# A pipelined transformer kernel: the first iterations written out by engine, and a new order in the loop and the end

### What is the reference?

```python
def _favor_phi(x, omega):
    x = x * D_HEAD ** (-0.25)
    u = jnp.einsum('bhsd,dm->bhsm', x, omega)
    nrm = 0.5 * jnp.sum(x * x, axis=-1, keepdims=True)
    phi = jnp.concatenate([jnp.exp(u - nrm), jnp.exp(-u - nrm)], axis=-1)
    return phi * M_FEAT ** (-0.5)

def _causal_linear_attention(Qp, Kp, V):      # chunks of 128 tokens
    ...
    scores = jnp.where(mask, jnp.einsum('bhcim,bhcjm->bhcij', Qc, Kc), 0.0)
    num = jnp.einsum('bhcij,bhcjd->bhcid', scores, Vc) + jnp.einsum('bhcim,bhcmd->bhcid', Qc, kv_pre)
    den = scores.sum(-1) + jnp.einsum('bhcim,bhcm->bhci', Qc, ks_pre)
    return (num / (den[..., None] + ATT_EPS)).reshape(b, h, s, d)

for l in range(6):                            # attention stack
    q, k, v = (proj(W[l], b[l]) for W, b in ((Wq, bq), (Wk, bk), (Wv, bv)))
    a = _causal_linear_attention(_favor_phi(q, omega[l]), _favor_phi(k, omega[l]), v)
    ...
    a = jnp.einsum('bsd,de->bse', a, Wo[l]) + bo[l]
    h1 = _layer_norm(out + a, g1[l], be1[l])
    y = jax.nn.relu(jnp.einsum('bsd,df->bsf', h1, W1[l]) + bf1[l])
    out = _layer_norm(h1 + jnp.einsum('bsf,fd->bsd', y, W2[l]) + bf2[l], g2[l], be2[l])

for blk in range(3):                          # feed-forward stack
    y = _qlora_linear(h, ...first of the block...)
    y = gelu(_layernorm(y, ln_gamma[blk], ln_beta[blk]))
    h = _qlora_linear(y, ...second of the block...) + h

x = x + _layernorm(attention_stack(_layernorm(x)))
x = x + _layernorm(feed_forward_stack(_layernorm(x)))
```

### What was edited?

Iterations -1 to 2 leave the loop and become one list `begin()` for each engine, with its own order and its own PSUM banks (BEGIN); the loop runs for it = 3 to 18 and has no conditions. In the loop `attend_chunks` now stands first, for task `it - 1`, instead of last for task `it`, the turned attention comes before the query projection, and VectorE spreads the four state additions of a task over two iterations in another way (one in its own, three in the next). The warming matmuls of the first iterations are placed anew; `keep_warm_beside` goes. On VectorE the statistics, variances and normalisations of the four input blocks become separate calls. In `end()` each engine's calls are put in another order, with other banks.

```diff
@@ -39,27 +39,36 @@
 L0, L1, L2, L3, P0, P1, O0, O1 = range(TASKS - 2 * NBLK, TASKS)
 INPUTS = range(-NBLK, 0)
 LAST = 19
-ITERATIONS = range(-1, LAST)
-
-
-STEADY = [("KT", 0, (7,)), ("HT", 2, (6,)), ("SC", 0, (0, 1, 2, 3)), ("XD", 3, (6,)), ("W1b", 2, (5,)),
-          ("T", 1, (4,)), ("W1a", 2, (7,)), ("VP", -1, (6,)), ("QP", -1, (5,)), ("AT", 1, (4,)), ("KP", -1, (7,)),
...
+ITERATIONS = range(3, LAST)
+
+
+STEADY = [("AVM", 1, (4, 5)), ("HT", 2, (6,)), ("KT", 0, (7,)), ("SC", 0, (0, 1, 2, 3)), ("XD", 3, (6,)),
+          ("W1b", 2, (5,)), ("T", 1, (4,)), ("W1a", 2, (7,)), ("VP", -1, (6,)), ("AT", 1, (4,)), ("QP", -1, (5,)),
+          ("KP", -1, (7,)), ("W2", 2, (6,)), ("WO", 1, (4,)), ("KV", 0, (5,)), ("LQK", -1, (0, 1, 2, 3))]
+BEGIN = [("XD", -4, (7,)), ("KP", 0, (5,)), ("QP", 0, (6,)), ("VP", 0, (7,)), ("LQK", 0, (0, 1, 2, 3)),
+         ("XD", -3, (4,)), ("KT", 0, (6,)), ("SC", 0, (0, 1, 2, 3)), ("KP", 1, (5,)), ("QP", 1, (4,)),
+         ("VP", 1, (7,)), ("KV", 0, (6,)), ("LQK", 1, (0, 1, 2, 3)), ("AVM", 0, (4, 5)), ("XD", -2, (6,)),
...
@@ -122,6 +131,8 @@
 
     if step == "LQK" and t in PREFIX:
         return BANKS[step][KEYS_BANK:]
+    if (step, t) in BEGIN_BANKS:
+        return BEGIN_BANKS[step, t]
     return END_BANKS[step, t] if (step, t) in END_BANKS else BANKS[step]
 
...
-                def keep_warm_beside(n, bank):
-
-
-                    for _ in range(n):
-                        nc.tensor.matmul(P[:, bank, TOK:TOK + CH], IDN[:, :], IDN[:, :], start=False, stop=False,
-                                         skip_group_check=True)
-
...
+                def keep_warm_later(n):
+
+                    pe.wait_ge(col_ready, 1)
+                    keep_warm(n, WARM_LATER)
...
+                def begin():
+                    keep_warm(4)
+                    x_by_feature(-4)
+                    logit_tables()
+                    feature_tables()
+                    project(0, "KP", D)
+                    project(0, "QP", 0)
+                    values(0)
+                    project_low(0, "KP", D)
+                    project_low(0, "QP", 0)
+                    keep_warm_later(4)
+                    keep_warm(3, WARM_LATER)
+                    logits(0)
+                    keep_warm(3, WARM_LATER)
+                    x_by_feature(-3)
+                    keys_by_token(0)
+                    scores(0)
+                    project(1, "KP", D)
+                    project(1, "QP", 0)
+                    project_low(1, "KP", D)
+                    project_low(1, "QP", 0)
+                    values(1)
+                    key_values(0)
+                    logits(1)
+                    attend_chunks(0)
+                    x_by_feature(-2)
+                    keys_by_token(1)
+                    attend_state(0)
+                    scores(1)
+                    values(2)
+                    attention_by_token(0)
+                    project(2, "QP", 0)
+                    project_low(2, "QP", 0)
+                    project(2, "KP", D)
+                    attention_by_feature(0)
+                    project_low(2, "KP", D)
+                    key_values(1)
+                    out_projection(0)
+                    logits(2)
+                    attend_chunks(1)
+                    keys_by_token(2)
+                    h1_by_feature(0)
+                    attend_state(1)
+                    scores(2)
+                    x_by_feature(-1)
+                    first_product(0, "W1b", (2, 3))
+                    attention_by_token(1)
+                    first_product_low(0, "W1b", (2, 3))
+                    first_product(0, "W1a", (0, 1))
+                    first_product_low(0, "W1a", (0, 1))
+                    project(3, "KP", D)
+                    project(3, "QP", 0)
+                    project_low(3, "KP", D)
+                    attention_by_feature(1)
+                    key_values(2)
+                    project_low(3, "QP", 0)
+                    values(3)
+                    out_projection(1)
+                    second_product(0, "W1b", (2, 3))
+                    second_product(0, "W1a", (0, 1))
+                    logits(3)
+
                 def layers(it):
...
+                    attend_chunks(it - 1)
+                    h1_by_feature(it - 2)
+                    keys_by_token(it)
+                    attend_state(it - 1)
+                    scores(it)
+                    x_by_feature(it - 3)
+                    first_product(it - 2, "W1b", (2, 3))
+                    first_product_low(it - 2, "W1b", (2, 3))
+                    attention_by_token(it - 1)
+                    first_product(it - 2, "W1a", (0, 1))
+                    first_product_low(it - 2, "W1a", (0, 1))
+                    values(it + 1)
+                    attention_by_feature(it - 1)
+                    project(it + 1, "QP", 0)
+                    project_low(it + 1, "QP", 0)
+                    project(it + 1, "KP", D)
+                    project_low(it + 1, "KP", D)
+                    second_product(it - 2, "W1b", (2, 3))
+                    out_projection(it - 1)
+                    key_values(it)
+                    logits(it + 1)
+                    second_product(it - 2, "W1a", (0, 1))
...
+                    keys_by_token(O1)
                     attention_by_token(O0)
                     key_values(O1)
                     attention_by_feature(O0)
                     bank_free(0, 1)
+                    add_row(L_1[0], QB[:, 0, :], 0)
                     out_projection(O0)
                     attend_chunks(O1)
                     attend_state(O1)
-                    add_row(L_1[0], QB[:, 0, :], 0)
                     attention_by_token(O1)
                     h1_by_feature(O0)
+                    attention_by_feature(O1)
+                    first_product(O0, "W1b", (2, 3))
+                    first_product(O0, "W1a", (0, 1))
+                    out_projection(O1)
...
+                def begin():
+                    weights_qk(0)
+                    x_hi(-4)
+                    x_exact(-4)
+                    lines_squares(0, "KP", 1)
+                    lines_squares(0, "QP", 0)
+                    phi_q_of_parity(0, 0)
+                    phi_k(0)
+                    phi_q_of_parity(0, 1).then_inc(q_read, 1)
+                    x_hi(-3)
+                    x_exact(-3)
+                    keys_by_token(0)
+                    lines_squares(1, "KP", 1)
+                    lines_squares(1, "QP", 0)
+                    phi_k(1)
+                    phi_q_of_parity(1, 1)
+                    phi_q_of_parity(1, 0).then_inc(q_read, 1)
+                    x_hi(-2)
+                    x_exact(-2)
+                    attn_copy(0)
+                    weights_1(0)
+                    keys_by_token(1)
+                    lines_squares(2, "QP", 0)
+                    attention_features(0)
+                    lines_squares(2, "KP", 1)
+                    phi_k(2)
+                    phi_q_of_parity(2, 0)
+                    phi_q_of_parity(2, 1).then_inc(q_read, 1)
+                    keys_by_token(2)
+                    h1_hi(0)
+                    h1_exact(0)
+                    attn_copy(1)
+                    x_hi(-1)
+                    x_exact(-1)
+                    hidden_layer(0, "W1b", (2, 3))
+                    hidden_layer(0, "W1a", (0, 1))
+                    attention_features(1)
+                    weights_qk(1)
+                    lines_squares(3, "QP", 0)
+                    lines_squares(3, "KP", 1)
+                    weights_1(1)
+
                 def layers(it):
...
+                    phi_k(it)
+                    phi_q_of_parity(it, 0)
+                    phi_q_of_parity(it, 1).then_inc(q_read, 1)
+                    h1_hi(it - 2)
+                    h1_exact(it - 2)
+                    attn_copy(it - 1)
+                    keys_by_token(it)
+                    x_hi(it - 3)
+                    x_exact(it - 3)
+                    hidden_layer(it - 2, "W1b", (2, 3))
+                    hidden_layer(it - 2, "W1a", (0, 1))
+                    attention_features(it - 1)
+                    lines_squares(it + 1, "QP", 0)
+                    lines_squares(it + 1, "KP", 1)
...
+                def first_statistics(p):
+                    dve.wait_ge(x_in[p], 16)
+                    both_chunks(NST[:, p], XI[:, p]).then_inc(n_stats, 1)
+
+                def first_variance(p):
+                    dve.wait_ge(n_stats, p + 1)
+                    nc.vector.tensor_scalar(NVE[:, p, :], NST[:, p, :, SQUARES], 1.0 / D, LN_EPS, ALU.mult, ALU.add) \
                         .then_inc(n_var, 1)
 
-                def normalise(n, dst, src):
-
-                    dve.wait_ge(n_rstd, n + 1)
+                def first_normalise(p):
+
+                    dve.wait_ge(n_rstd, p + 1)
                     for s in range(CPT):
```

(166 more changed lines are left out.)

312 lines of the change are left out of this document (66 added, 246 removed), and 5 rows, old and new, of the table BEGIN.

### Where does the old version spend its time?

One profiled execution on the slowest core, in us unless ns is written; L12 is line 12 of the kernel. 1 busy time (PEld: TensorE's weight loads), 2 busy tenths in 40 slices (PEclk: granted clock), 3 DMA queues, 4 the chain that ended last, 5 costly groups with the idle time before them and its releaser, 6 DMA issues.

```text
span 317.7 us, 15331 instructions; the slowest of 8 cores (315.1 to 317.7 us)
## 1 busy us (share of the span) xinstructions
PE 300.8 (95%) x6483; PEld 257.9 (81%) x6483; DVE 243.2 (77%) x615; ACT 214.3 (67%) x463; POOL 163.1 (51%) x225
## 2 busy tenths in 40 slices
PE   7998999999999999999999999999999999799993
PEld 7876988888988888888888888888888777678882
DVE  4789688688788788788788778778898759837765
ACT  2566876876876877876877876787865776453440
POOL 3514556553756553756553765563855352034432
PEclk9999999999999999999999999999999999989999
DMA  7331011021001021011022011022000000000000
GB/s 116 122 101 66 11 52 38 2 71 61 12 22 37 3 70 64 8 53 38 2 70 67 5 54 38 2 70 70 3 2 5 2 2 3 4 2 0 0 2 33
DMA packets 4630, 10.99 MB, mean 35 GB/s; under 512 B 652, under 2 KB 2004, under 8 KB 4564
## 3 DMA queue, kind: packets, MB, share of 16 engines
q1 hardware_dynamic: 4032, 9.66, 9.6%
q10 hardware_dynamic: 532, 0.37, 1.1%
HBM read 9.76 MB, written 0.26 MB: 32 GB/s over the span
## 4 chain that ended last, share of the span: by engine, by line
PE 85%; DVE 6%; issue 4%; ACT 3%; POOL 1%; POOLq 0%; DVEq 0%; ACTq 0%
PE banks L707 13%; PE banks L534 8%; PE banks L624 7%; PE banks L687 7%; PE banks L632 7%; PE banks L555 6%; PE banks L641 6%; PE banks L571 5%; PE banks L601 4%; PE banks L659 4%; PE banks L588 4%; PE banks L694 3%; PE banks L650 3%; PE banks L510 2%; PE banks L606 2%
## 5 line engine op out<-in xcount | busy, mean ns | idle before, releaser
L1412 DVE TENSOR_TENSOR scores_masked<-banks,causal 128x1024 f32<-128x1024 f32 x44 | 53.7, 1224 | 6.8 <-PE banks L534 4.9
L707 PE MATMUL banks<-w_ffn,ff_feat 128*128 128x128 f32 x352 | 49.6, 286 | 0.7 <-ACT ff_feat L1165 0.7
L707 PEld LDWEIGHTS banks<-w_ffn,ff_feat 128*128 128x128 f32 x352 | 42.3, 191 | 8.7 <-issue 7.6
L1883 POOL TENSOR_TENSOR ln_rstd<-ln_var_eps,minus_half 128x2 f32<-128x2 f32 x22 | 16.9, 769 | 52.6 <-DVE ln_var_eps L1445 52.4
L1081 ACT ACTIVATE lines_squares<-banks,b_qk 128x256 f32<-128x256 f32 x92 | 36.3, 475 | 5.2 <-PE banks L606 4.8
L1165 ACT ACTIVATE ff_feat<-banks,tables_by_feature 128x256 f32<-128x256 f32 x88 | 36.7, 475 | 4.5 <-PE banks L694 3.7
L1887 POOL TENSOR_TENSOR ln_rstd<-ln_var_eps,minus_half 128x2 f32<-128x2 f32 x22 | 21.6, 982 | 34.0 <-DVE ln_var_eps L1456 33.9
L1103 ACT ACTIVATE phi_k<-banks 128x512 f32<-128x512 f32 x24 | 14.4, 598 | 25.7 <-PE banks L624 25.7
L534 PE MATMUL banks<-phi_q_by_parity,phi_k 32*64 32x128 f32 x1408 | 28.0, 279 | 1.0 <-issue 1.0
L1509 DVE TENSOR_TENSOR state<-state,kv_of_own_head 128x128 f32<-128x128 f32 x90 | 27.1, 301 | 2.2
L1095 ACT ACTIVATE phi_q_by_parity<-banks,other_head_bias 128x512 f32<-128x512 f32 x44 | 27.7, 686 | 0.0
(11 more groups left out here) (159 smaller groups left out, 771.2 us busy)
## 6 DMA issues: line engine op xcount, KB each, us to landing
w_ffn<-packed_w_ffn SPq DMA_DIRECT2D x6, 512.0 KB, 4.2
layer_rows<-packed_layer_rows SPq DMA_DIRECT2D x5, 512.0 KB, 3.7
w_attn<-packed_w_attn SPq DMA_DIRECT2D x5, 256.0 KB, 2.6
x_in_tok<-x SPq DMA_DIRECT2D x4, 128.0 KB, 6.2
q_int<-packed_q_int SPq DMA_DIRECT2D x1, 384.0 KB, 3.0
lora_a<-packed_lora_a SPq DMA_DIRECT2D x1, 384.0 KB, 3.3
q_bias_rows<-packed_q_bias SPq DMA_DIRECT2D x1, 384.0 KB, 3.4
layer_rows<-packed_layer_rows SPq DMA_DIRECT2D x1, 320.0 KB, 8.1
```

The lines of the kernel that those rows point to most:

```text
L707: ins = nc.tensor.matmul(chunks("W2", t)[:, s, :], Y[:, t % 2, f, CH * s:CH * s + CH], WD[:, l, f, :], start=(first and s == 0 and f == ti ...
L1412: nc.vector.tensor_tensor(SM[:, 2 * pair:2 * pair + 2].rearrange("p g f s a i -> p (g f s a) i"), P[:, 2 * pair:2 * pair + 2, :].rearrange ...
```

### How long did it take before?

| | before |
|---|---|
| median of 3 runs | 319.25 us (319.19 to 320.79) |
| profiled execution's own time | 319.46 us |
| its span on the slowest core | 317.7 us |
| TensorE busy | 300.8 us (95%) |
| VectorE busy | 243.2 us (77%) |
| ScalarE busy | 214.3 us (67%) |
| GpSimd busy | 163.1 us (51%) |
| the chain that ended last | TensorE 85%, VectorE 6%, issue 4%, ScalarE 3%, GpSimd 1% |

### Faster or slower?

New time over old: 0.9959, so close to no change.

| | before | after |
|---|---|---|
| median, 20 runs each | 320.29 us (318.86 at best) | 319.0 us (318.16 to 320.14) |
| ratio of the times | 1 | 0.9959, 95% interval 0.9942 to 0.9976 |
| span of the slowest core in the profiled execution | 317.7 us | 317.8 us |
| mean span of the eight cores | 316.66 us | 316.06 us |

The kernel is faster by 0.4%, about 1.3 us; 3.5 us had been forecast. Executions in which the cores of one die ran at a lower clock are left out of the ratios; one experiment had too few others for a ratio.

A forecast was written before the change was run, and what follows sets the result against it. The prediction took the loop to be bound by TensorE, busy 41.79 of 42 us. From 319.25 us it took 2 (start), 0.8 (end waits) and 0.7 (clock), giving 315.75 us; predicted 315.8 us, range 313.0 to 318.6 us.

The forecast's parts named there:

- The new start: Start, iteration 0: of 2.9 us in warming calls and waits for ScalarE, 2 us were expected back.
- Six warming calls leave the first iteration: Start: calls of 0.83 and 0.94 us between real work in iteration 0 move ahead of the first scores, where TensorE waited.
- VectorE gets the work in the order in which TensorE asks.: Start: the new list gives ScalarE and VectorE the task's work in TensorE's order; part of the 2 us.
- The two waits for ScalarE (0.58 and 0.59 us) go.: Start: waits ahead of the keys-by-values product and the output projection, counted in the 2.9 us of which 2 us return.
- The loop costs what it did.: Sixteen loop iterations, about 11.7 us each: same matmuls in nearly the same order, conditions free on chip, so no change.
- The rival that the turned attention and the late state additions would stall every iteration by 0.3 us: Loop: 16 longer TensorE waits add 4.8 us, kernel takes 320.5 us; a slower kernel was given 0.09.
- The end gains 0.8 us from waits and 0.7 us from the clock.: End part from 268 us: 0.8 us back from 2.3 us idle, 0.7 us from the clock's 1.7 us loss.
- The wait ahead of the output projection: End part: a TensorE wait of 0.95 us now has the bias row in it; among waits expected to return 0.8 us.
- The clock gives 0.7 us back.: End part: TensorE at 0.79 of its clock for 8 us loses 1.7 us; 0.7 us of it expected back.

### Why was the prediction wrong?

The forecast was 315.8 us (313.0 to 318.6), a gain of 3.5 us. Measured were 319.0 us and a gain of 1.3 us: the direction was right, the size was not, and the time lies outside the range.

**Main cause.** The new start, forecast to gain 2 us, gained nothing. Up to the scores of task 3 it takes 44.03 us in the mean of the cores, where the old one took 43.41: by this count 2.6 us short of the forecast. It holds up its own first transposes and logits. With the two faults below mended and all else as changed, the scores of task 3 came 1.0 us earlier, at 43.03 us, and the kernel took 0.9883 (0.9851 to 0.9915) of the time before, against 0.9959 (0.9942 to 0.9976) as changed. The other 1.6 us was not there to be had by these mends: TensorE's waits between the scores of task 0 and of task 3 add up to 2.0 us before and 2.2 us after, as new ones took the place of the old. With the start alone put back the kernel took 0.9931 (0.9906 to 0.9956); this overlaps with 0.9959, so whether the new start is slower than the old one, and by how much, is less sure than that it gained nothing.

1. *Six warming calls leave the first iteration and stand "where TensorE waited anyhow", 1.8 us back.* This step failed. Seven calls ahead of the logits do fill a wait, the one for ScalarE's squares. But four stand ahead of the first transposes of x, straight behind the ten of the old warm-up. In the kernel after, the 28 records of these 14 calls on core 1 take 6.2 us and the transposes start at 7.6 us, on VectorE's x that was ready at 5.1; in the mean of the cores they start at 7.10 us instead of 5.72, and at 5.75 us with the four calls taken out. I counted the calls that left iteration 0 and not the place where they went. A call at the very start also costs more: one record lasts 421 ns there and 275 ns from 10 us on, and a call takes 0.44 us (6.2 / 14) against 0.25 us (1.72 / 7). The change comes from one record to the next, at 4.9 to 7.5 us by core, and just there the trace has its first entry of the granted clock, to full speed. The page's clock row reads full speed ahead of it as well, where the trace has no entry. The Trainium skill, "TensorE: Matmul & The Clock Gate", Part 1, states that TensorE starts at 1.2 GHz and is released to 2.4 GHz by activity; the records' pace and that first entry agree.

2. *"VectorE gets the work in the order in which TensorE asks."* It does not. The logit weights stand behind the statistics of three later input blocks, and the x of two of them lands as late as 10 us. On four of eight cores the logits waited 0.30 to 1.17 us for them. Without the four warming calls that wait grew to 2.42 us on one core and the scores of task 0 stayed at 14.50 us; only with both mended did they come at 14.16 us, and those of task 3 at 43.03 us. The same holds for ScalarE: it makes query features ahead of the keys' features that TensorE turns first, which leaves a wait of 0.33 us on every core, where there was none, and of 0.94 us in the mean once the other two faults are mended.

3. *The two waits for ScalarE (0.58 and 0.59 us) go.* Right: on the slowest core there is no such wait for the first and 0.15 us for the second. This and the calls gone from between the work made the stretch from task 0 to task 3 0.6 us shorter, but not by the 2 us, since new waits stand there: for the masked scores (0.64 us), for ScalarE's squares (0.35 us), for the state (0.18 us) and stops without a wait (0.59 us, means of the cores).

4. *The loop costs what it did.* Right by net effect, 190.20 and 189.91 us, but not by its reason, so this is in part luck. The new order shortened the median iteration from 11.73 to 11.54 us, and stops of TensorE in every fourth one took much of it back: those from tasks 12 and 16 grew from 12.21 and 12.08 to 12.81 and 12.32 us. In these stops TensorE waits for its own instructions: each ends 1.2 to 1.6 us after a transfer of the instruction queue. Their length depends on the load of the next attention weights: with it issued one iteration earlier, the 16 iterations took 188.37 us and the kernel 0.9908 (0.9876 to 0.9939) of the time before. It depends on what stands ahead in the program as well: with the four first warming calls taken out, the 16 iterations took 188.46 us. The rival that the turned attention and the late state additions would stall every iteration by 0.3 us did not come about.

5. *The end gains 0.8 us from waits and 0.7 us from the clock.* With the clock up the end did gain 0.85 us, but by luck: the terms behind it are others. It gained 1.55 us ahead of the scores of O0, which the sum put at nothing; 1.16 us of this is idle time of TensorE, in the main waits for the state and for ScalarE's squares (0.47 and 0.53 us) that went. And it lost 0.7 us behind the scores of O1, where the forecast had its gain. With the old end alone the kernel took 0.9992 (0.9974 to 1.001) of the time before, so the new end carries the measured gain. The wait ahead of the output projection shrank from 0.95 to 0.42 us as argued; but the bias row had filled another wait, ahead of the turn of O1's attention output, which grew from 0.27 to 0.89 us: the work had been in use as filler already. And the table of the gelu, 1.28 us, now stands ahead of the copy of O1's keys; behind it, 0.4 of the 0.7 us came back. The Trainium skill, "ScalarE: Activation LUTs", "What ACT_TABLE_LOAD costs", gives 1283 ns for the load and 1380 ns for a drain; the trace agrees on the load, while the next instruction starts 0.02 us after it (268.82 + 1.28 = 270.10, then 270.12), so no such drain follows here. The other 0.3 us were not taken apart.

6. *The clock gives 0.7 us back.* It gave nothing: it falls on five of eight cores instead of four. Before, a fall cost a core 1.4 us of the last stretch (47.3 against 45.9 us), after it 1.0 us (47.6 against 46.6 us). The idle time of TensorE ahead of it, 2.3 us of 8 on the slowest core, did not shrink, as there the waits were moved and not removed.

### What carries over to other kernels?

When a list of calls is rewritten, follow each filler call to where it went as well as from where it came: ahead of the first real work, a filler that lasts past the moment its input is ready is plain delay. In an in-order engine's list, nothing that waits for a late transfer may stand before what another engine needs now. A wait that a moved piece of work fills has its counterpart where the piece stood; cost both. And a saving of 0.1 to 0.2 us per iteration has to be read from every iteration of the trace, as stops at a few of them can take it back.

### What was not expected of the hardware?

- TensorE stopped for 0.4 to 1.3 us in the middle of a run of equal matmuls, with no semaphore in play, because its own instructions came late: 171 stops without a wait, of over 0.3 us, in nine traces each end 1.2 to 1.6 us after the end of a 16 KB transfer of the instruction queue. The stops stand at fixed counts of the program: the one in the iteration of task 12 comes behind 3446 matmul records in the changed kernel and also without four calls (8 records) at the start, which makes it the 55th record of the scores in one and the 63rd in the other. Moving a 256 KB load by one iteration cut it from 0.5 to 1.3 us down to at most 0.23 us, core by core; taking out the four calls cut the iteration from task 4 from 12.28 to 11.80 us.
- The clock of TensorE reached full speed at 4.9 to 7.5 us by core in one execution of the changed kernel, so the same 28 warming records ended between 6.6 and 7.8 us.
- The transfer of one 128 KB block of x, issued within the first 3.1 us, landed only at about 10 us on some cores, and the changed kernel's scores of task 0 started between 13.7 and 15.1 us by core.
